# Rotary attention: the mask copied into the scores' banks, keys zeroed at their copy, the embedding in two halves

### What is the reference?

```python
h = _L0_tok_ref(x, L0_tok_Wp, L0_tok_b)                # patches @ Wp.T + b + positions
h = _layernorm(h + _L0_attn_ref(h, wq, wk, wv, wo))

def _L0_attn_ref(x, wq, wk, wv, wo):                   # B, T, D = 64, 64, 256; H = 16 heads, dk = 16
    q, k, v = proj(wq), proj(wk), proj(wv)             # (B, H, T, dk)
    q, k = _rope(q, cos, sin), _rope(k, cos, sin)
    scores = einsum('bhnd,bhmd->bhnm', q, k) / sqrt(dk)
    scores = where(causal, scores, -inf)
    head = einsum('bhnm,bhmd->bhnd', softmax(scores), v)
    return concat(head) @ wo.T
```

### What does the change do?

The mask matmuls go. Instead ScalarE copies the mask (in float32) into the scores' banks right behind the exponential, and the products of queries and keys accumulate on it; one matmul at the start opens the banks. `slots` holds queries and keys as they are, so four transposes suffice, and the zeros come at the copies from PSUM: ScalarE copies the keys scaled by a column of ones and zeros per partition, and VectorE copies them again scaled by the opposite column. The embedding of the next tile, 18 matmuls ahead of the value projection, is split: 9 behind the value projection, 9 behind the transposes of the probabilities. VectorE's addition of the positions (`embedded`) moves behind its copy of the probabilities. The transposes of queries and keys no longer wait for the copies of the values.

```diff
@@ scalar
+                def seed(t):
+                    wait(act, shift_ready, 2 * t)
+                    nc.scalar.copy(ps_sc[:, :].rearrange("p (j n) -> p j n", n=DIM),
+                                   mask_f[:, :].unsqueeze(1).to_broadcast([P, 4, DIM])).then_inc(seeded, 1)
...
                         nc.scalar.activation(probs[:, :], shifted[:, :], ACT.Exp,
                                              scale=float(DK0) ** -0.5).then_inc(probs_ready, 1)
+                    if on(t, N):
+                        seed(t)
                     if on(t, N):
                         wait(act, v_done, t + 1)
...
                         wait(act, qkT_done, t + 1)
                         wait(act, scores_done, t)
-                        nc.scalar.copy(qkT[:, :, :].rearrange("p a b -> p (a b)"),
-                                       ps_qkT).then_inc(qkT_ready, 1)
+                        nc.scalar.copy(qkT[:, 0:2, :].rearrange("p a b -> p (a b)"), ps_qkT[:, 0:DIM])
+                        nc.scalar.activation(qkT[:, 2:4, :].rearrange("p a b -> p (a b)"), ps_qkT[:, DIM:2 * DIM],
+                                             ACT.Copy, scale=k_rows[:, 0:1]).then_inc(qkT_ready, 1)
...
@@ vector
-                        nc.vector.tensor_tensor(slots[:, 0:DIM], rot_a[:, 0:DIM], rot_b[:, 0:DIM], ALU.add)
-                        spread = slots[:, DIM:].rearrange("p (v pair w d) -> p v pair w d", v=2, w=2, d=DK0)
-                        ka, kb = (r[:, DIM:].rearrange("p (pair v d) -> p v pair d", v=2, d=DK0) for r in (rot_a, rot_b))
-                        for v in range(2):
-                            ins = nc.vector.tensor_tensor(spread[:, v, :, v, :], ka[:, v, :, :], kb[:, v, :, :], ALU.add)
-                        ins.then_inc(rotated, 1)
+                        nc.vector.tensor_tensor(slots[:, :], rot_a[:, :], rot_b[:, :], ALU.add).then_inc(rotated, 1)
...
-                    if on(t + 1, N):
-                        embedded(t + 1)
                     if on(t - 2, N):
                         root(t - 2)
...
                                               ps_t[:, 512:1024]).then_inc(pT_b_ready, 1)
+                    if on(t + 1, N):
+                        embedded(t + 1)
+                    if on(t, N):
+                        wait(dve, qkT_done, t + 1)
+                        wait(dve, qkT_ready, t + 1)
+                        nc.vector.tensor_scalar(qkT[:, 4:6, :].rearrange("p a b -> p (a b)"), ps_qkT[:, DIM:2 * DIM],
+                                                k_rows[:, 1:2], None, ALU.mult).then_inc(qkT_odd, 1)
+                    if on(t - 1, N):
                         o3 = ps_o[:, 0:HEADS0 * VW].rearrange("p (n d) -> p n d", d=VW)
                         wait(dve, pv_done, t)
...
@@ tensor
                 def scores(half):
-                    for bank in range(2):
-                        nc.tensor.matmul(ps_s[:, bank, half, :], ident_bf[:, :], mask[:, :], start=True, stop=False,
-                                         skip_group_check=True)
...
                         wait(pe, qkT_ready, t)
-                        wait(pe, shift_ready, 2 * t - 2)
+                        wait(pe, qkT_odd, t)
+                        wait(pe, seeded, t)
+                        pe.nop(nofuse=True)
                         scores(0).then_inc(half_scores, 1)
...
                         wait(pe, half_scores, t)
+                        pe.nop(nofuse=True)
                         scores(1).then_inc(scores_done, 1)
...
-                    if on(t + 1, N):
-                        embed(t + 1)
...
                         ins.then_inc(v_done, 1)
+                    if on(t + 1, N):
+                        embed(t + 1, 0)
                     if on(t - 1, N):
                         wait(pe, probs_ready, t)
                         wait(pe, res_ready, t - 1)
                         transposes(ps_t, probs, PAIRS).then_inc(pT_done, 1)
+                    if on(t + 1, N):
+                        embed(t + 1, 1)
                     if on(t, N):
                         wait(pe, rotated, t + 1)
-                        wait(pe, v_ready, t + 1)
-                        transposes(ps_qkT, slots, 6).then_inc(qkT_done, 1)
+                        transposes(ps_qkT, slots, 4).then_inc(qkT_done, 1)
```

More of the change, by code:

```diff
@@ L37 @@
 MASKED = -1.0e30
-CONSTANTS = 6
+CONSTANTS = 7
 EPS = 1e-5
@@ L177, in embed_and_rotary_attention @@
         rope_s = sb("rope_s", [P, 2 * DIM])
-        mask = sb("mask", [P, DIM], BF16)
         mask_f = sb("mask_f", [P, DIM])
+        k_rows = sb("k_rows", [P, 2])
         wmax = sb("wmax", [P, 2])
@@ L189, in embed_and_rotary_attention @@
         rot_b = sb("rot_b", [P, 2 * DIM])
-        slots = sb("slots", [P, 3 * DIM])
+        slots = sb("slots", [P, 2 * DIM])
         qkT = sb("qkT", [P, 6, P])
@@ L211, in embed_and_rotary_attention @@
         ps_qk, ps_v = ps_p[:, 0:2, :], ps_p[:, 2:4, 0:P]
-        ps_qkT = ps_p[:, 0:3, :].rearrange("p a b -> p (a b)")
+        ps_qkT = ps_p[:, 0:2, :].rearrange("p a b -> p (a b)")
         ps_o = ps("ps_o", [P, HEADS0 * VW + P])
@@ L225, in embed_and_rotary_attention @@
         qkT_done, qkT_ready = sem("qkT_done"), sem("qkT_ready")
-        half_scores = sem("half_scores")
+        half_scores, opened, seeded, qkT_odd = sem("half_scores"), sem("opened"), sem("seeded"), sem("qkT_odd")
         scores_done, shift_ready, probs_ready = sem("scores_done"), sem("shift_ready"), sem("probs_ready")
@@ L274, in _ @@
                 for dst, name in ((ident, "ident"), (posb, "pos"), (tokb, "tok_b"), (rope_c, "rope_c"),
-                                  (rope_s, "rope_s"), (mask_f, "mask0")):
+                                  (rope_s, "rope_s"), (mask_f, "mask0"), (k_rows, "k_rows")):
                     act.dma_start(dst[:, :], A[name]).then_inc(consts_in, 16)
@@ L280, in _ @@
                 act.wait_ge(consts_in, 16 * CONSTANTS)
-                nc.scalar.copy(mask[:, :], mask_f[:, :])
                 nc.scalar.copy(ident_bf[:, :], ident[:, :]).then_inc(w_hi, 1)
+                def seed(t):
+                    wait(act, shift_ready, 2 * t)
+                    nc.scalar.copy(ps_sc[:, :].rearrange("p (j n) -> p j n", n=DIM),
+                                   mask_f[:, :].unsqueeze(1).to_broadcast([P, 4, DIM])).then_inc(seeded, 1)
                 def normalise(t):
@@ L325, in body @@
                         wait(act, scores_done, t)
-                        nc.scalar.copy(qkT[:, :, :].rearrange("p a b -> p (a b)"),
-                                       ps_qkT).then_inc(qkT_ready, 1)
+                        nc.scalar.copy(qkT[:, 0:2, :].rearrange("p a b -> p (a b)"), ps_qkT[:, 0:DIM])
+                        nc.scalar.activation(qkT[:, 2:4, :].rearrange("p a b -> p (a b)"), ps_qkT[:, DIM:2 * DIM],
+                                             ACT.Copy, scale=k_rows[:, 0:1]).then_inc(qkT_ready, 1)
+                act.wait_ge(opened, 1)
                 in_turn(body, N)
@@ L337, in _ @@
                     for b in range(2):
-                        nc.gpsimd.memset(vpair[tile][b][:, :, :], 0.0)
-                nc.gpsimd.memset(slots[:, :], 0.0).then_inc(setup_pool, 1)
+                        ins = nc.gpsimd.memset(vpair[tile][b][:, :, :], 0.0)
+                ins.then_inc(setup_pool, 1)
                 pool.wait_ge(setup_pool, 1)
@@ L552, in _, with embed @@
             def _(pe):
[L553 to L556, removed]
+                def embed(t, part):
+                    if part == 0:
+                        wait(pe, x_split, 2 * t + 2)
+                        wait(pe, h0_ready, t)
+                    k = slice(PC // 2 * part, PC // 2 * (part + 1))
+                    ins = split_matmul(nc, emb, both(x_hi, x_lo, P)[k], wp_k[k], first=part == 0, last=part == 1)
+                    if part == 1:
+                        ins.then_inc(emb_done, 1)
                 def transposes(dst, src, n):
@@ L650, in _ @@
                 pe.wait_ge(w_lo, 1)
-                embed(0)
+                embed(0, 0)
+                embed(0, 1)
                 pe.wait_ge(consts_in, 16 * CONSTANTS)
                 pe.wait_ge(w_hi, 4)
+                for bank in range(2):
+                    ins = nc.tensor.matmul(ps_sc[:, bank * 512:(bank + 1) * 512], ident_bf[:, :],
+                                           parts["wqkv"][0][:, 0:512], start=True, stop=True)
+                ins.then_inc(opened, 1)
                 pe.wait_ge(w_lo, 3)
@@ L2032, in _tables @@
         "mask0": np.tile(causal, (2, 4)),
+        "k_rows": (np.arange(P)[:, None] % SLOT // DK0 == np.arange(2)[None]).astype(np.float32),
         "fold": np.concatenate([np.tile(np.eye(64), (1, TOK)), np.tile(causal1, (1, TOK))], 1).astype(np.float32),
```

### What does the profiler show before the change?

The page is one execution under the profiler, slowest core; times in us unless marked ns, Lnnn a source line. Parts: engine busy times, 40 slices in busy tenths (PEclk is TensorE's granted clock), DMA queues, the critical chain, the costliest instruction groups (busy, mean ns, idle before and its releaser), DMA issues. The chain is left out here.

```text
span 1561.2 us, 40735 instructions
## 1 busy us (share of the span) xinstructions
PE 1319.5 (85%) x14887; PEld 993.4 (64%) x14911; DVE 1076.2 (69%) x2237; ACT 793.6 (51%) x1487; POOL 542.2 (35%) x672
## 2 busy tenths in 40 slices
PE   5899999996856699999999999999721699999566
PEld 3677777774233488888888888888511344444344
DVE  4877777775988677777777777777469344444577
ACT  2344444443955455555555555555332366666355
POOL 3233333332545212222222222221145466666223
PEclk9999999997966799999999999999855799999899
DMA  7020200000000620000000000000042433334674
GB/s 291 2 83 2 83 2 3 2 2 1 0 0 0 170 56 12 9 9 8 9 9 9 12 9 9 9 9 9 10 155 61 179 131 134 132 128 131 199 215 145
DMA packets 35017, 95.22 MB, mean 61 GB/s; under 512 B 5296, under 2 KB 14640, under 8 KB 33712
## 3 DMA queue, kind: packets, MB, share of 16 engines
q1 hardware_dynamic: 24496, 63.10, 12.4%
q0 software_dynamic: 9216, 28.32, 5.3%
q10 hardware_dynamic: 1152, 1.64, 0.3%
HBM read 65.78 MB, written 27.26 MB: 60 GB/s over the span
## 5 line engine op out<-in xcount | busy, mean ns | idle before, releaser
L1146 POOL TENSOR_TENSOR normed<-probs,inv 128x512 f32<-128x512 f32 x64 | 66.7, 1042 | 469.7 <-DVE inv L1234 469.7
L85 PE MATMUL ps_p<-h1T_hi,wqkv_hi 128*128 128x256 bf16 x768 | 211.8, 276 | 7.5 <-DVE h1T_lo L1179 5.3
L86 PE MATMUL ps_p<-h1T_lo,wqkv_hi 128*128 128x256 bf16 x768 | 210.6, 274 | 0.0
L87 PE MATMUL ps_p<-h1T_hi,wqkv_lo 128*128 128x256 bf16 x768 | 210.5, 274 | 0.0
L1066 ACT COPY qkv<-ps_p 64x512 f32<-64x512 f32 x192 | 110.6, 576 | 146.6 <-PE ps_p L87 146.5
L1249 DVE TENSOR_TENSOR oT_lo<-ps_o,oT_hi 64x256 bf16<-64x256 f32 x256 | 108.0, 422 | 83.0 <-ACT oT_hi L1111 80.4
L1188 DVE COPY qkv<-ps_p 64x512 f32<-64x512 f32 x192 | 131.0, 684 | 8.3 <-PE ps_p L87 3.6
L1749 ACT COPY ps_eu<-bias_e 128x1024 f32 x72 | 73.1, 1017 | 93.6 <-DVE g L1786 81.1
L1825 PE MATMUL ps_eu<-we_hi,xT_hi 128*128 x288 | 110.7, 384 | 5.9 <-issue 2.3
L1111 ACT CAST oT_hi<-ps_o 64x256 bf16<-64x256 f32 x256 | 93.8, 366 | 33.6 <-PE ps_o L1355 31.3
L1825 PE MATMUL ps_eu<-we_hi,xT_lo 128*128 x286 | 109.4, 383 | 0.8
(11 more groups left out here) (288 smaller groups left out, 3719.2 us busy)
## 6 DMA issues: line engine op xcount, KB each, us to landing
pair_g<-gated_rows SPq DMA_DIRECT2D x32, 512.0 KB, 4.0
patches<-patches_in SPq DMA_DIRECT2D x3, 3072.0 KB, 10.0
stage_we<-we_in SPq DMA_DIRECT2D x16, 512.0 KB, 4.6
qkv<-fold_in SPq DMA_DIRECT2D x2, 2048.0 KB, 17.8
h_rows<-h SPq DMA_DIRECT2D x32, 128.0 KB, 1.7
bias_e<-be_in SPq DMA_DIRECT2D x1, 4096.0 KB, 14.7
tower_out<-c_final SPq DMA_DIRECT2D x32, 128.0 KB, 3.3
patches<-patches_in SPq DMA_DIRECT2D x1, 2304.0 KB, 7.9
```

Source lines behind the costliest of these rows:

```text
L85: nc.tensor.matmul(out, sh, mh, start=first and k == 0, stop=False)
L86: nc.tensor.matmul(out, sh, ml, start=False, stop=False)
L87: ins = nc.tensor.matmul(out, sl, mh, start=False, stop=last and k == n - 1)
```

### How fast was the old version?

| | us |
|---|---|
| median of three runs | 1565.29 |
| the profiled execution's own time | 1562.99 |
| its span in the profile | 1561.2 |
| TensorE busy | 1319.5 (85%) |
| VectorE busy | 1076.2 (69%) |
| ScalarE busy | 793.6 (51%) |
| TensorE busy from 120 to 160 us | 38.87 of 40.00 |
| VectorE, ScalarE, GpSimd busy from 120 to 160 us | 30.95, 18.12, 14.55 |

### Faster or slower?

The kernel now needs 0.60% less time.

The changed kernel takes 1555.85 us (median of four, 1553.78 to 1556.36) against 1565.03 us (1564.04 to 1565.97) for the kernel before: a ratio of 0.9940, with a 95% interval of 0.9926 to 0.9954, or 9.2 us less. Its profiled execution took 1555.81 us.

A forecast was written before the change was run, and what follows sets the result against it. ScalarE's copies after the exponential were taken to set the value products' start: 0.35 us earlier, about 0.1 us taken back by key copies, net 0.2 to 0.35 us, 8.5 us over 30 tiles: 1565.3 - 8.5 = 1556.8 us, range 1547 to 1567.

The forecast's parts named there:

- the mask part: Rotary attention: four mask matmuls leave TensorE, 0.77 us busy per tile; little returns, VectorE already waits 0.61 us for transposed attention.
- ScalarE's chain of exponential, mask copy, value copies and probability copy: Steady rotary tile: after the exponential, copies of 1.02, 1.12 and 0.59 us let value products start 0.35 us earlier.
- The key copies: Ahead of the reciprocals: two ScalarE copies for one of 0.80 us, then 0.42 us on VectorE, take back about 0.1 us.
- The way to the other side: Scaled copy and handovers outlast the value products by 0.3 us more: 0.15 us lost per tile, about 1570 us; slower 0.14.

### Why was the prediction right in size, and where its account was not?

The main cause of the 9.2 us: in the steady tile the value products start 3.92 us behind the start of the exponential instead of 4.34 us, so a tile takes 9.98 us instead of 10.40. Before, they came behind TensorE's six transposes of queries and keys, which had waited for the value copies and ended 4.40 us behind the exponential's start; now TensorE is through at 3.68 us, and they wait for VectorE's copy of its half of the probabilities, which ends at 3.82 us instead of 4.06.

Two parts of the change bring them forward. With the keys spread by VectorE again, and with that six transposes that wait for the value copies, the value products came at 4.06 us; with the embedding whole again, and with that VectorE's addition of the positions ahead of its copy, at 4.12 us. The mask's move from TensorE to ScalarE does not: with the mask back on TensorE they stayed at 3.92 us. It keeps the rest of the tile at 6.06 us, which with the mask matmuls behind the new key copies is 6.20 us.

- The time. Forecast were 1556.8 us and 0.2 to 0.35 us a tile over 30 tiles; measured were 1555.85 us and 0.42 us. From the fifth tile to the 31st the lead over the kernel before grows from 0.56 to 11.41 us. The last tile and the way out of the stage give 1.6 us of it back (the MLP's first table load is at 376.19 against 385.99 us, 9.8 us earlier), and the first four tiles had gained nearly nothing. So a larger gain per tile over fewer tiles came out near the forecast, and that is luck in part. The two profiled executions as a whole are 7.2 us apart (1562.99 and 1555.81 us); no run shows where the other 2.6 us go behind this stage, and single executions of the changed kernel differ by as much.
- "Little of the mask part comes back as time, since VectorE waits for the copied attention anyway." Right. That wait stayed at 0.61 us a tile, and putting the mask matmuls back cost 0.14 us a tile, not the 0.77 us of busy time that left TensorE.
- "ScalarE's chain of exponential, mask copy, value copies and probability copy sets the start of the value products." This step failed. With neither mask copy nor mask matmuls ScalarE's half of the probabilities ended 0.92 us ahead of VectorE's, and the tile stayed at 9.98 us. VectorE's half ends last, 0.21 us behind ScalarE's. With VectorE's statistics moved behind that copy the value products started 0.27 us earlier, and then came right behind ScalarE's half and TensorE's transposes. Before the change ScalarE's chain did not set it either: it was through 0.31 us ahead of the value products, and TensorE's transposes were the last. The prediction followed one engine's queue to the wait and did not add up VectorE's, which has no wait between the copy of the attention and that point. That the sum came out near was luck: 3.99 us from exponential to value products were forecast, 3.92 measured, but ScalarE's chain, forecast to end at 3.79 us, ended at 3.61, and VectorE's, which is not in the sum, at 3.82.
- "The key copies take back about 0.1 us." In the change itself they took nothing: from the value products to the next exponential it is 6.06 us before and after, though VectorE's part took 0.48 us and not 0.42. The chain is just as long as the one beside it, the value products themselves (VectorE's key copy ends at 160.44, the reciprocals start at 160.46). It shows as soon as something else is added or taken away: 0.14 us when the mask matmuls stand behind it, 0.15 us when the value products start earlier. The way to the other side, in which the key copies outlast the value products by 0.3 us, did not come about.
- What the prediction left out: the ramp, the first tiles in which the pipeline fills. Two of VectorE's roundings of the MLP's weights fell onto GpSimd's subtraction and took 2.38 and 2.54 us instead of 1.29 and 1.23, TensorE idled over 3 us ahead of the output projection, and its granted clock fell to a mean of 0.56 in one stretch of 6 us (the kernel before has 0.72 in the same stretch), that is, mostly the lower of its two levels, 1.2 GHz. The lead went from 1.97 us to 0.02 us over the second to fourth tile. Moving the roundings by part of a tile brought the kernel to 1549.21 us, 6.6 us less. Not all of this is the change's doing, since the kernel before idled 2.71 and 1.74 us at the same places; the two meetings with GpSimd are.

The Trainium skill's "SBUF — State Buffer", section "Who interferes with whom", says that GpSimd and a VectorE `tensor_scalar` in its two-port mode exclude each other, the later one waiting for the other's end. The trace agrees: the rounding that started at 51.58 us ended at 53.96, 1.09 us behind the end of GpSimd's subtraction at 52.87, and the one that started at 68.19 ended at 70.73, 1.08 us behind the end of the next at 69.65. That second subtraction had started at 67.23, while the rounding ahead ran until 68.15, and ended 1.50 us behind it. In which mode VectorE ran, the trace does not show.

What stays open: how the 6.6 us of the moved roundings divide between the overlap, the idle time of TensorE and the lower clock. They were moved together, and no run takes them apart. Nor does a run tell how much of the 0.42 us a tile is owed to VectorE's shorter queue and how much to TensorE's: the run with the keys spread and the run with the embedding whole each undo a move on both engines.

### What carries over to other kernels?

Before pricing a shift of work, write down, for the wait that ends last, when each of its releasers would end after the change; here three engines reach the value products within 0.21 us of each other, so an extra 1.01 us on ScalarE was free, while 0.75 us of work moved behind VectorE's copy was worth 0.12 us a tile. Do the same for the kernel as it is: the engine that was last before (TensorE) need not be the one that limits the gain (VectorE). Work taken off the busiest engine is worth only what the chain behind it lets through: 0.14 us of 0.77. And look at the ramp of a pipelined stage by itself: a shift of a few microseconds can bring two engines' instructions together that had just missed each other.

### What did the runs show of the hardware?

Two banks of PSUM that ScalarE fills with the mask (128x1024 float32, 1.01 us) are accumulated upon by matmuls in every tile, after one matmul each has opened them at the start of the kernel. A copy scaled by a value per partition takes ScalarE 0.48 us for 128x256 from PSUM, where the plain copy takes 0.37, and VectorE 0.48 us. VectorE's 128x2048 `tensor_scalar` and GpSimd's subtraction, each at 1.2 to 1.3 and 1.64 us alone, took 2.38 and 2.54 us, and 2.42 us, where they met.
